# A slot for each absolute sum, tile 1's rows and the first running sum on GpSimd, and small identity products in the first pauses of an eight-core transformer layer

### Which function is being tuned?

```python
xn = layernorm(x)                                  # over 1024 values
# attention part
h_mean = mean(xn, axis=1)                          # per sequence
omega = antisymmetric(h_mean @ omega_proj_w.T + omega_proj_b)   # 64x64
G = I + omega + omega@omega/2 + omega@omega@omega/6
lie = (xn[:, :, :64] @ G) @ omega_out_w.T + omega_out_b
v = h_mean @ vq_proj_in_w.T + vq_proj_in_b
code = codebook[argmax(normalize(v) @ normalize(codebook).T)]
vq = code @ vq_proj_out_w.T + vq_proj_out_b
attn = rmsnorm(xn + omega_mix*lie + vq_mix*vq, norm_w)
# ffn part, 1024 -> 4096 -> 1024
bw(w) = mean(abs(w), axis=1) * sign(w)
ffn = gelu(xn @ bw(w1).T + b1) @ bw(w2).T + b2
out = x + attn + ffn
```

### What does the change do?

The absolute sums of w1 get 32 slots in place of 8, in the space that `t1` and `sum1` use later, so they no longer wait for the ones product. GpSimd scales tile 1's rows and forms the running sum of the first eight groups, which was VectorE's. The identity and the bias are loaded from the SP queue. `rs` becomes two GpSimd operations, with the epsilon added by VectorE. The copies of tile 1's transposes are split by half between VectorE and ScalarE, and those of tile 0 are distributed anew. TensorE multiplies the identity by itself, 20 times before tile 0's transposes and 10, 10, 10 and 5 times behind them.

```diff
-TR_AT = {4: (0,), 5: (1,), 6: (2,), 7: (3,)}
+TR_AT = {4: (0, 1), 5: (2,), 6: (3,)}
+ALPHA_BEHIND = {8: 3, 10: 4, 12: 5, 16: 6, 22: 7, 29: 8, 31: 9}
 def signs_by(i):
     if i < LAG:
-        return i + 4
+        return max(4, i + 3)
...
+    def wabslot(i):
+        return wab[:, 128 * i: 128 * (i + 1)] if i < 8 else wab2[:, 128 * (i - 8): 128 * (i - 7)]
+    def tr_by_act(t, j, hf):
+        if t == 0 and j < 3:
+            return j == 0
+        return hf == 1
...
     # sync_prog
-        for g in range(4):
-            prep_load(g)
+        prep_load(0)
+        prep_load(1)
+        sy.dma_start(out=eyef[:], in_=eye_h[:, :]).then_inc(ld_eye, 16)
+        prep_load(2)
+        prep_load(3)
         for i in range(4):
             w_load(i)
+        sy.dma_start(out=b1c[:], in_=b1_h[:, :]).then_inc(ld_b1, 16)
...
     # gpsimd_prog, rs
             g.wait_ge(dve_mv, gg + 1)
-            g.tensor_tensor(ve[:, c: c + 1], mv[:, 2 * c + 1: 2 * c + 2], konst[:, 0:1], ALU.add)
-            g.tensor_tensor(ve[:, 4 + c: 5 + c], mv[:, 2 * c: 2 * c + 1], konst[:, 4:5], ALU.mult)
-            g.drain()
-            g.tensor_tensor(stt[:, rc(gg): rc(gg) + 1], ve[:, c: c + 1], konst[:, 1:2], ALU.pow)
-            g.drain()
-            g.tensor_tensor(stt[:, nmc(gg): nmc(gg) + 1], ve[:, 4 + c: 5 + c], stt[:, rc(gg): rc(gg) + 1],
-                            ALU.mult).then_inc(pool_rs, 1)
+            g.tensor_tensor(stt[:, rc(gg): rc(gg) + 1], ve[:, c: c + 1], konst[:, 1:2], ALU.pow).then_inc(pool_pw, 1)
+            g.wait_ge(pool_pw, gg + 1)
+            g.tensor_scalar(stt[:, nmc(gg): nmc(gg) + 1], mv[:, 2 * c: 2 * c + 1], stt[:, rc(gg): rc(gg) + 1], -1.0,
+                            ALU.mult, ALU.mult).then_inc(pool_rs, 1)
...
-        g.dma_start(out=eyef[:], in_=eye_h[:, :]).then_inc(ld_eye, 16)
-        g.dma_start(out=b1c[:], in_=b1_h[:, :]).then_inc(ld_b1, 16)
+        def row(gg):
+            t, j = gg // 4, gg % 4
+            g.wait_ge(pe_tr, 2 * j + 2)
+            g.drain()
+            g.tensor_scalar(rowbuf(t, j), pslot(gg), stt[:, rc(gg): rc(gg) + 1], stt[:, nmc(gg): nmc(gg) + 1],
+                            ALU.mult, ALU.add).then_inc(pool_row, 1)
+        def add_rows(gg):
+            g.drain()
+            if gg == 0:
+                g.tensor_scalar(acc[:], pslot(gg), stt[:, rc(gg): rc(gg) + 1], None, ALU.mult).then_inc(pool_acc, 1)
+            else:
+                g.tensor_scalar(pslot(gg), pslot(gg), stt[:, rc(gg): rc(gg) + 1], None, ALU.mult)
+                g.drain()
+                g.tensor_tensor(acc[:], acc[:], pslot(gg), ALU.add).then_inc(pool_acc, 1)
-        for gg in range(8):
-            rs(gg)
+        for gg in range(4):
+            rs(gg)
+        for gg in range(4, 8):
+            rs(gg)
+            row(gg)
+        for gg in range(8):
+            if gg == 0:
+                g.wait_ge(act_row, 4)
+            add_rows(gg)
...
     # tensor_prog
+        def keep_warm(n):
+            for _ in range(n):
+                t_.matmul(KB[6][:, 0:128], eyeb[:, :], eyeb[:, :], start=True, stop=True)
+        keep_warm(20)
         for j in range(4):
             tr(0, j)
+            keep_warm(10 if j < 3 else 5)
...
     # vector_prog; stats ends with the epsilon, and the order of the lead-in is
         for g in range(4):
             stats(g)
-        copy_tr(0, 0)
         copy_tr(0, 1)
+        copy_tr(0, 2)
         copy_tr(0, 3)
...
+        copy_tr(1, 1)
         red(4)
+        copy_tr(1, 2)
         red(5)
-        copy_tr(1, 2)
+        copy_tr(1, 3)
         alpha(2)
         red(6)
         red(7)
-        red(8)
...
+        for i in range(8, 32):
+            red(i)
+            if i in ALPHA_BEHIND:
+                alpha(ALPHA_BEHIND[i])
...
     # scalar_prog
         rows(0, 0)
+        copy_tr(0, 0)
+        rows(0, 1)
+        rows(0, 2)
         sgn(0)
-        for j in range(1, 4):
-            rows(0, j)
-        copy_tr(0, 2)
-        for i in range(1, 4):
-            sgn(i)
+        rows(0, 3)
+        copy_tr(0, 3)
+        sgn(1)
+        sgn(2)
+        sgn(3)
         for i in range(32 + LAG):
             for w in range(signs_by(i - 1) if i else 4, signs_by(i)):
                 sgn(w)
             if i < 32:
                 gelu(0, i)
-            if i < 4:
-                rows(1, i)
-            if i in (4, 6):
-                copy_tr(1, i - 3)
+            if 2 <= i < 6:
+                copy_tr(1, i - 2)
```

More of the change, by code:

```diff
@@ L164, in build_program @@
     acc = sb("acc", [128, D], F32)
-    t1 = sb("t1", [128, 16 * 512], FP8)
-    sum1 = sb("sum1", [128, 16 * 128], BF16)
     xh = sb("xh", [65, 5 * 512], BF16)
     stt = sb("stt", [128, 2 * NGRP], F32)
+    wab2 = sb("wab2", [128, 24 * 128], F32)
     eyef = sb("eyef_s", [128, 128], F32)
@@ L224, in build_program @@
     wab = over(wreg, "wab", [128, 8 * 128], F32, 12288)
+    t1 = over(wab2, "t1", [128, 16 * 512], FP8, 0)
+    sum1 = over(wab2, "sum1", [128, 16 * 128], BF16, 8192)
     sum2 = over(acc, "sum2", [128, 16 * 128], BF16, 0)
@@ L266, in build_program @@
     pool_rs = sem("pool_rs"); pool_r2 = sem("pool_r2"); pool_cbn = sem("pool_cbn"); pool_vq = sem("pool_vq")
+    pool_ms = sem("pool_ms"); pool_pw = sem("pool_pw")
+    pool_row = sem("pool_row"); pool_acc = sem("pool_acc")
+    act_row = sem("act_row"); pool_one = sem("pool_one")
     def xn_of(t):
@@ L315, in trbank, with tr_count @@
         n = 2 * j + hf
[L316 to L323, removed]
+        return KB[(3, 4, 5, 0, 1, 2, 3, 7)[n]] if t == 0 else KB[(3, 4, 5, 7)[n % 4]]
+    def wabslot(i):
[4 more added lines that the diff above has]
+        return hf == 1
+    def tr_count(t, j, hf, act):
+        return sum(1 for tt in range(2) for jj in range(4) for h in range(2)
+                   if (tt, jj, h) <= (t, j, hf) and tr_by_act(tt, jj, h) == act)
     def rowbuf(t, j):
@@ L338, in prep_load @@
             if 8 <= g < 11:
-                sy.wait_ge(dve_acc, 8)
+                sy.wait_ge(pool_acc, 8)
             elif g >= 11:
-                sy.wait_ge(dve_acc, g - 2)
+                sy.wait_ge(dve_acc, g - 10)
             sy.dma_start(out=pslot(g), in_=x_h[128 * g: 128 * (g + 1), :]).then_inc(p_landed(g)[0], 16)
@@ L352, in xb_load @@
             if 4 * t + j >= 10:
-                sy.wait_ge(act_xnb, 4 * t + j - 1)
+                sy.wait_ge(act_xnb, 4 * t + j - 9)
             else:
@@ L378, in turn @@
         def turn(t, j):
-            sy.wait_ge(act_xnb, 4 * t + j + 1)
+            sy.wait_ge(act_xnb, 4 * t + j - 7)
             sy.wait_ge(pe_h1, 32 * t)
@@ L389, in def_load @@
             else:
-                sy.wait_ge(dve_acc, NGRP)
+                sy.wait_ge(dve_acc, NGRP - 8)
             sy.dma_start(out=xslot(d, j),
@@ L486, in r2 @@
             g.wait_ge(act_sq, n + 1)
-            g.tensor_tensor(ve2[:, c: c + 1], ms[:, c: c + 1], konst[:, 2:3], ALU.add)
-            g.drain()
+            g.tensor_tensor(ve2[:, c: c + 1], ms[:, c: c + 1], konst[:, 2:3], ALU.add).then_inc(pool_ms, 1)
+            g.wait_ge(pool_ms, n + 1)
             g.tensor_tensor(rstd2[:, c: c + 1], ve2[:, c: c + 1], konst[:, 1:2], ALU.pow).then_inc(pool_r2, 1)
         def store(t, j):
+            if t == 2:
+                g.wait_ge(ld_op[j], 16)
             if t < NDEF:
@@ L506, in store_def @@
                         in_=xslot(d, j), accum_op=ALU.add).then_inc(st_d[e % 2], 16)
-        g.dma_start(out=eyef[:], in_=eye_h[:, :]).then_inc(ld_eye, 16)
-        g.dma_start(out=b1c[:], in_=b1_h[:, :]).then_inc(ld_b1, 16)
+        def row(gg):
[12 more added lines that the diff above has]
+                g.tensor_tensor(acc[:], acc[:], pslot(gg), ALU.add).then_inc(pool_acc, 1)
         g.wait_ge(dve_init, 1)
         g.tensor_tensor(vqs[:, :], konst[0:1, 3:4], konst[0:1, 3:4], ALU.pow)
-        for gg in range(8):
-            rs(gg)
+        for gg in range(4):
[3 more added lines that the diff above has]
+            row(gg)
+        for gg in range(8):
+            if gg == 0:
+                g.wait_ge(act_row, 4)
+            add_rows(gg)
+        g.drain()
+        g.memset(xh[64:65, :], 1.0).then_inc(pool_one, 1)
+        g.drain()
         g.wait_ge(dve_init, 2)
@@ L589, in tr @@
         def tr(t, j):
-            t_.wait_ge(act_xnb, 4 * t + j + 1)
+            t_.wait_ge(pool_row if t else act_row, j + 1)
             b = rowbuf(t, j)
@@ L594, in tr @@
                 n = 2 * j + hf
+                if t == 0 and n == 6:
+                    t_.wait_ge(act_tr, 1)
                 if t == 1 and j >= 2:
-                    if tr_by_act(1, j - 2):
-                        t_.wait_ge(act_tr, tr_count(1, j - 2, True) - 1 + hf)
+                    if tr_by_act(1, j - 2, hf):
+                        t_.wait_ge(act_tr, tr_count(1, j - 2, hf, True))
                     else:
-                        t_.wait_ge(dve_tr, tr_count(1, j - 2, False) - 1 + hf)
+                        t_.wait_ge(dve_tr, tr_count(1, j - 2, hf, False))
```

(40 more changed lines are left out.)

### What did one profiled run look like?

How to read it: one execution, slowest core, us unless ns; L and a number is a source line. 1 busy time by engine, 2 the same in 40 slices (tenths; PEclk the granted TensorE clock), 3 DMA queues, 4 the chain that set the end, 5 groups by cost and what they waited for, 6 DMA issues and landing times.

```text
span 1816.5 us, 24363 instructions; the slowest of 8 cores (1813.2 to 1816.5 us)
## 1 busy us (share of the span) xinstructions
PE 1782.6 (98%) x8272; PEld 873.0 (48%) x8272; DVE 1019.7 (56%) x1321; ACT 685.8 (38%) x857; POOL 233.7 (13%) x483
## 2 busy tenths in 40 slices
PE   5999999999999999999999999999999999999998
PEld 3554445454454444544444445454544545454453
DVE  6756456364445557466545655647455564745556
ACT  5785114133052341513504436153443615344250
POOL 3000134101212214100100010100001010000101
PEclk9999999999999999999999999999999999999999
DMA  8656455586424335168321151503315141331402
GB/s 265 214 165 221 140 148 177 125 237 152 138 72 139 128 84 177 53 162 227 82 93 47 47 162 36 139 36 101 109 47 162 34 140 37 99 110 47 140 1 70
DMA packets 114770, 216.33 MB, mean 119 GB/s; under 512 B 65733, under 2 KB 65830, under 8 KB 114650
## 3 DMA queue, kind: packets, MB, share of 16 engines
q1 hardware_dynamic: 102554, 171.55, 33.0%
q0 software_dynamic: 12096, 43.22, 7.5%
HBM read 158.12 MB, written 41.94 MB: 110 GB/s over the span
## 4 chain that ended last, share of the span: by engine, by line
PE 94%; DMA 2%; DVE 2%; issue 1%; DVEq 1%; ACT 0%; ACTq 0%; SPq 0%; POOLq 0%; POOL 0%
PE K L621 45%; PE K L637 22%; PE K L644 21%; PE K L793 2%; DMA wreg<-w2t 1%; PE K L709 1%; PE K L710 1%; DMA wreg<-opwz 1%; DVE wreg L894 1%; DMA out<-zbuf 0%; PE K L805 0%; PE K L782 0%; DVEq L1036 0%; PE K L602 0%; DMA pring<-x 0%
## 5 line engine op out<-in xcount | busy, mean ns | idle before, releaser
L621 PE MATMUL K<-xn_a,s1T 128*128 128x512 bf16 x3840 | 850.1, 381 | 7.0 <-ACT g L1289 5.8
L1289 ACT ACTIVATE g<-K,b1c_s,alpha 128x512 bf16<-128x512 f32 x512 | 396.2, 776 | 632.2 <-PE K L621 622.2
L621 PEld LDWEIGHTS K<-xn_a,s1T 128*128 128x128 fp8e4 x3840 | 435.1, 113 | 407.2 <-issue 16.7
L637 PE MATMUL K<-s2T,g 128*128 128x512 fp8e4 x1856 | 403.8, 379 | 0.0
L637 PEld LDWEIGHTS K<-s2T,g 128*128 128x128 bf16 x1856 | 181.0, 98 | 219.3 <-issue 3.2
L644 PE MATMUL K<-s2T,g 128*128 128x512 fp8e4 x1024 | 228.9, 379 | 0.0
L1024 DVE TENSOR_TENSOR preb<-preb,K 128x512 f32<-128x512 f32 x64 | 43.9, 686 | 323.6 <-PE K L710 323.6
L644 PEld LDWEIGHTS K<-s2T,g 128*128 128x128 bf16 x1024 | 100.1, 98 | 120.9
L1350 ACT ACTIVATE junk<-preb 128x1024 bf16<-128x1024 f32 x64 | 67.8, 1060 | 152.5 <-DVE preb L1025 148.6
L1340 ACT ACTIVATE preb<-zbuf,stt 128x1024 f32<-128x1024 f32 x48 | 59.4, 1238 | 152.0 <-DMA zbuf<-x 97.8
L644 PE MATMUL K<-t,sum 128*128 128x512 fp8e4 x512 | 114.4, 379 | 0.0
(11 more groups left out here) (190 smaller groups left out, 1262.4 us busy)
## 6 DMA issues: line engine op xcount, KB each, us to landing
pring<-x SPq DMA_DIRECT2D x75, 512.0 KB, 4.5
xbr<-x SPq DMA_DIRECT2D x56, 512.0 KB, 6.3
out<-zbuf POOLq DMA_DIRECT2D x55, 512.0 KB, 3.4
wreg<-opwz SPq DMA_DIRECT2D x64, 384.0 KB, 5.6
zbuf<-x SPq DMA_DIRECT2D x48, 512.0 KB, 4.4
wreg<-w2t SPq DMA_DIRECT2D x32, 512.0 KB, 4.7
wreg<-w1t SPq DMA_DIRECT2D x16, 512.0 KB, 5.8
out<-pring POOLq DMA_DIRECT2D x16, 512.0 KB, 6.9
```

What stands on the lines that cost most here:

```text
L621: mm = t_.matmul(bank[:, :], s1v[:, m, :, c], src[:, 512 * c: 512 * (c + 1)], start=(c == 0), stop=(c == 7))
L637: mm = t_.matmul(bank[:, :], gsrc[:, 512 * k + 128 * j: 512 * k + 128 * (j + 1)], s2T[:, D * k + 512 * hf: D * k + 512 * (hf + 1)], start= ...
L1289: s.activation(g_of(t)[:, 512 * m: 512 * (m + 1)], KB[q % 3][:, :], AF.Gelu, bias=b1c[:, m: m + 1], scale=alpha1[:, m: m + 1]).then_inc(ac ...
```

### How long did it take before?

| what | value |
|---|---|
| median of three | 1818.64 us |
| the profiled execution | 1818.08 us |
| its span | 1816.5 us (cores 1813.2 to 1816.5) |
| PE busy | 1782.6 us (98%) |
| DVE, ACT, POOL busy | 56%, 38%, 13% |
| granted clock, cores | 0.995 to 0.997 |
| PE in 40 slices | first 5 tenths, then 9 or more, the last 8 |

### What was predicted before the run?

TensorE was taken as saturated past about 50 us, so only earlier savings count: 2.2 + 1.0 + 3.5 + 1.5 = 8.2 us, less 1 us for new waits, giving 1811.4 us, range 1807.0 to 1816.5.

### Did it help?

Change in run time: -0.35%.

The kernel after takes 1812.01 us in the median (before, in the same comparison, 1818.68 us). The ratio is 0.9965 with a 95% interval of 0.9954 to 0.9976: 0.35% faster. The profiled execution took 1811.74 us, with a span of 1810.2 us on the slowest core (core 0) and 1805.7 us on the fastest.

The account below looks back on a forecast made before the run.

Parts of the forecast that it names:

- the lead-in: Stretch before about 50 us, past which TensorE is saturated (98% busy); savings there should reach the end nearly whole.
- the first pause: TensorE's 13.1 us wait for its first transpose; the first block's start was to move from 20.44 to near 18.2 us: 2.2 us.
- the clock at the start: First sixteen products of the first layer: small identity products may warm the engine, 1.0 of the possible 1.9 us.
- the second pauses: TensorE's waits between 35 and 50 us, laid to tile 1's rows in ScalarE's order: 3.5 us, plus 1.5 us half clock.
- GpSimd's stall of 3.5 us: GpSimd idle from near 7.25 to 10.75 us, its end fitting the bias's landing; requests and drains leave that path.
- the new stretch: Fourth group's statistics start at 12.1 us when its data arrive; power, row, transpose and copies end near 18.2 us.
- what was possible: At the first layer's first sixteen products, a possible clock gain of 1.9 us, of which 1.0 us was taken.
- new waits: Waits the change might itself create, place not named; 1 us of the summed gain was given back for them.
- The size of GpSimd's rows: Tile 1's 128x1024 rows on GpSimd may cost 2 to 3 us each, estimated from its small operations.
- the other side: Slow GpSimd operations, or VectorE held at a shared port, stall tile 1's transposes: 1822 us; chance of slower 0.05.
- Freed slots: More slots for w1's absolute sums in VectorE's work: off the path, no gain counted.
- The running sums: Sums missing from VectorE's work after the change: off the path, no gain counted.

### Why was the prediction right on the time and wrong on two of its reasons?

**The main cause.** The kernel is 6.7 us faster (1812.01 against 1818.68 us) because TensorE loses less in its first 60 us, and the largest part, 3.9 us of the 7.2 us gained by then in the mean of the cores, comes from how tile 1's transposes are placed and copied out of PSUM. Before, ScalarE copied two of the four groups whole, each behind a GELU that first waited for an alpha; TensorE stood 1.8 and 2.3 us for these copies and then ran at half clock (eight products in 3.3 us instead of 1.9). The change puts the transposes up to one step earlier, gives each engine half of every copy, and lets ScalarE's halves follow the GELUs of blocks 2 to 5 in place of 4 and 6. Only the second wait is saved by this: where the first one was, TensorE now waits 2.7 us for a sign behind the same GELU. From the fourth to the fifth alpha product (the products with ones that mark the ramp's progress) TensorE took 8.0 us before and 4.1 us with the change. With the steps and copies of before put back, and all else as in the change, it took 8.1 us again, the same two waits returned, and the kernel took 1818.57 us (1819.99 us for the kernel before on that chip). In the kernels with the new copies where another part of the change was taken back, it took 3.8 to 4.2 us. How the 3.9 us divide between the halves and the earlier steps is open, as the two were put back together.

**Where TensorE is saturated.** The prediction said that only the lead-in can move the end, and that its gain arrives nearly whole. The first held; of the second a fifth is missing: 7.2 us earlier at 58 us, 6.5 us where the second layer begins, 5.9 us at the end in the mean of the cores. In the first stretch, up to the second layer, part of the loss is a wait for GELUs, which come late behind signs that wait for loads of w2. This is the timeline after, core 4, where it was worst:

```profile
121.13 1.89 PE L661 MATMUL K<-xn_b,s1T 128*128 128x512 bf16 x8 [0.77 <-ACT g L1324]
...
128.11 1.06 ACT L1313 ACTIVATE s2T<-wreg 128x1024 fp8e4<-128x1024 f32 x1 [2.46 <-DMA wreg<-w2t]
129.07 1.43 ACT L1324 ACTIVATE g<-K,b1c_s,alpha 128x512 bf16<-128x512 f32 x2
...
129.98 1.89 PE L661 MATMUL K<-xn_b,s1T 128*128 128x512 bf16 x8 [1.78 <-ACT g L1324]
```

These waits are 0.8 us in the mean of the cores and were 0.15 us before. That TensorE meets them because it is ahead is likely but not shown: ScalarE's signs waited for these loads before as well (7.3 us on core 4 between 85 and 155 us), and with eight slots for the sums in place of 32 the waits were 0.1 us in a kernel no faster. What took the last 0.6 us was not isolated; from the start of the second layer to the end the kernels of this case differ by up to 2 us.

**The sum.** The prediction's parts came to 7.2 us, and 7.2 us is what TensorE had gained at 58 us, but the parts did not: the first pause gave 0.4 us less than forecast, the clock at the start 1.1 us more, the second pauses 0.7 us less, and the 1.4 us that fade later were not in the sum. That the total of the prediction is 0.6 us off is partly luck.

**The first pause, 2.2 us forecast, 1.78 measured: size nearly right, reason incomplete.** The prediction blamed GpSimd's stall of 3.5 us, and it placed the stall rightly: with the identity's and the bias's loads requested elsewhere and nothing else changed, it vanished, though the drains stayed. But this alone moved the first block from 20.50 to 20.46 us and the time not at all (ratio 1.0, 0.9989 to 1.001). What held the second row was ScalarE's own list: the first sign stood second in it and waited for a weight block until 13.4 us. With that sign behind the four rows, and the stall left in place, the first block started 1.18 us earlier. The step that failed is the one that lays the old start of the first block to GpSimd's stall. The end of the new stretch was followed well, from the fourth group's data to about 18.2 us (18.54 measured on the same core); that in the old kernel ScalarE's list stood between the two was overlooked.

**The clock at the start, 1.0 us forecast, 2.1 measured there, about 1 at the end.** The small identity products do speed up what follows: sixteen products take 3.62 us instead of 5.46, and without the small products 6.44. Without them the first block was 0.2 us earlier, the first alpha product 2.2 us later, and the second layer only 0.25 us later in the profiled execution. The kernel then took 1813.66 us, 1.7 us above the change, in two comparisons whose intervals overlap, and the cores' mean span, in the median over the executions, was 1.1 us longer (1809.51 against 1808.40 us). So the forecast holds at the end, though it only took about half of what was possible and gave no reason for the half. The gain is partly taken back by a dip of the clock, which with the small products hit seven of eight cores between 38 and 60 us and without them three. Why it falls more often is open.

The Trainium skill, TensorE: Matmul & The Clock Gate, section "What's actually happening", says that the array's clock passes a gate with two ratios, set by how busy the engine has been, and that the same kernel can come out with different numbers of slow products. The traces here agree: the granted clock was 0.50 from 40 to 42 us on core 4, behind a pause of 2.7 us, and 1.00 from 45 to 50 us, and of eight cores with one program seven dipped.

**The second pauses, 5.0 us forecast less 1 for new waits, 3.3 measured: right size, wrong reason.** From the first alpha product to the seventh the change gains 3.3 us: it loses 1.1 up to the third, gains nothing up to the fourth, then 3.9 up to the fifth and 0.6 up to the seventh. The prediction named the halved copies among the remedies, but laid the pauses to tile 1's rows in ScalarE's list. With the rows on GpSimd and the copies as before, both waits for the copies were there. With the rows back on ScalarE and the new copies, neither was, but signs came late behind the rows: tile 1's first block was 1.5 us later and the kernel took 1815.65 us. So the rows' move is worth 2.0 us of mean span (1810.95 against 1808.91; 2.4 in the median over the executions), as a relief for the signs, and the copies and steps more (4.6 and 4.9 us, on another chip, where the kernel before is 0.9 us slower by the latter measure). The microsecond given back for new waits fits the 1.1 us lost up to the third alpha product. The 2.7 us for the sign behind the GELU were not foreseen; they took the place of the first copy's wait.

The Trainium skill, TensorE: Matmul & The Clock Gate, section "Architectural detail: the array is 16× 32×32, not 1× 128×128", calls the queues of ScalarE and VectorE strictly first in, first out. The timeline agrees: in the kernel before, two ready copies (1.08 us together) stood behind a GELU that idled 1.96 us for its alpha.

**The size of GpSimd's rows, 2 to 3 us forecast, 1.19 measured.** The estimate came from operations of one element per partition (0.19 to 0.55 us), which say little of 1024. The danger named for the other side (1822 us) had two halves. Slow rows that stall the transposes did not occur. That GpSimd holds VectorE up did not show either: VectorE's absolute sum on 128x1024 took 1.21 us in both kernels, after the change also while GpSimd worked on its large operations. The Trainium skill, GPSIMD Engine Reference, section 4.1, has one-input operations of GpSimd at about the line rate. For the row 1.19 us against ScalarE's 1.23 agrees; the multiplication with f32 output doesn't, with 2.85 us against 0.75 us on VectorE in the kernel before, and there the measurement decides.

**Off the path.** Freed slots were forecast to bring nothing; with eight slots again the kernel took 1812.01 us. The running sums that VectorE no longer forms were put off the path too, and that was not quite so: in the kernel before TensorE waited 0.3 us on core 4 for an absolute sum that stood behind the first of them, and from the fifth to the seventh alpha product it took 11.64 us in all three kernels with VectorE's old list and 11.08 or 11.09 in all five with the new one. The running sum takes GpSimd 42 us, and no engine waits for it in these traces; taking it back was not tried.

### What carries over to other kernels?

An early operation that becomes ready sooner helps only if the list of the next engine has nothing blocked in between: follow the last operation of the group to its consumer, not the first. Before naming an operation as the cause of a pause, look at what stands directly ahead of the awaited one in its engine's list: here copies and signs stood behind GELUs that waited for an alpha, and moving other work away left that as it was. A wait that has gone is saved only if no other one ends at the same place; the distance between two fixed points on the bounding engine tells it, where a list of waits doesn't. And small products in a pause speed up what follows at once, but their worth is to be read at the end: here 2.1 us at the start became about 1 us.

### What did the runs show of the hardware?

- GpSimd stood 3.5 us (3.8 in another kernel with the same requests) behind a drain while loads that it had requested were under way. It went on at 10.75 us, and the last of these loads landed at 10.6 us. It did not stand at all when another queue had requested them, with the same drains.
- GpSimd's `tensor_scalar` on 128x1024 took 1.19 us with two operands, a multiplication and an addition and bf16 output, and 2.85 us as a single multiplication with f32 output; the f32 addition of two tiles took 2.36 us. The output type and the number of operations differ together, so which of them counts is open.
- The granted clock reads 1.00 from 20 to 25 us in the kernel before, while sixteen products take 5.46 us that take 3.62 us with the small products ahead of them. From 40 to 42 us in the kernel after, slow products (eight in 3.32 us instead of 1.89) do go with a reading of 0.50. So at the start of these spans the durations show the slower pace and the column doesn't.
